# Cross-attention and mixture-of-experts kernel: another order of loads, splits and projections ahead of the loop

## The chip, the cores and the metric

The kernel runs on one core of a Trainium2 chip. The metric is the device time of one execution in microseconds. The profile is taken from one execution by the hardware profiler; its times count from the start of its span.

## The reference

The input x holds 16 batches of 256 tokens with 256 features, ctx the same. What is computed, in the reference's own terms:

```python
x = x + xattn(layernorm(x), ctx)        # 16 heads of 64; q, k, v, out projections with biases
n1 = layernorm(layernorm(x)) * g1 + b1n   # the block normalises its own input once more
y = n + self_attention(n1)              # n = layernorm(x); 16 heads of 16
out = x + y + moe(layernorm(y) * g2 + b2n)   # top 2 of 8 experts, capacity 1024, FFN 1024
```

Both softmaxes are exact, and the projections of the cross attention are done in three matmuls each: every f32 operand is split into a high part of type fp32r and the rest, and high x high, low x high and high x low are added.

## The kernel before

All queues are written out by hand: each engine has its own list of steps, and semaphores join them. Three stages follow one another: an opening ahead of the loop, a software-pipelined loop over the 16 batches (iterations 0 to 18, in which cross attention of batch i, projections of batch i+1, self attention of batches i-1 and i-2 and routing of batch i-3 lie side by side), and the experts. A step with the argument -1 is a step of the opening: it serves batch 0.

The opening, per engine and in its order:

- SyncE (SP) issues the DMAs: x and ctx of batch 0 (L1777, L1778), the weights Wq and Wk (L1784), thirteen small tensors, all counted by the one semaphore ld_small (L1785 to L1793), the weight Wv (L1795), x of batch 1 once the first layer norm is done (L1797), and then, after two waits, for pool_rest and for spare_ready (L1798, L1799), two tables and a block of zeros (L1801, L1802), Wo and the four weights of the self attention, counted by ld_self (L1804), and ctx of batch 1 (L1772). The weights go into buffers that are used for something else later (PN, Vx, PT).
- ScalarE (ACT) makes the high part of a weight in `split_hi` (L841: numbers 0, 1, 2 are Wq, Wk, Wv), transposed inputs in `T`, evicts projections of q with their bias (`q`, L857) and of v (`v`, L866), and does the exponentials (`x_exp`, L892). Its order is at L959 to L973.
- VectorE (DVE) makes the low parts (`split_lo`, L1107 and L1109; `T_lo`, L1180), the layer norm's statistics and application (`lnx_stats`, `lnx_apply`), scales the bias of q (L1354), evicts projections of k (`k`, L1189), and does row maxima (`x_max`, L1197) and reciprocals (`x_rec`, L1213). It also finishes spare_ids (L1352), which ends SyncE's wait. Its order is at L1344 to L1366.
- GpSimd (POOL) makes constants, waits for ld_small (L1608), finishes the layer norm of batch 1 (`rsqrt("x", 1)`, L1683), and then scales the first two exponentials (`norm_p`, L1657).
- TensorE (PE) runs the list of L702 to L716: transposes T, projections of q and k (`pe_qk`, twelve matmuls of 256 columns, two tiles of two heads each), of v (`pe_v`, six matmuls of 512 columns), and the scores of the first two pairs of heads (`pe_X1` with t = 0 and 1, L423).

Scores of a pair t need tile t of Q and of K, and `pe_qk` with n makes the tiles 2n and 2n+1; so t = 0 and t = 1 both need n = 0 alone. Projections share two PSUM banks in turn; `DENSE` gives each job its bank, and `Uses` counts how often a bank has been used by then: a job waits until the use before it in its bank has been evicted. On bank 1 the opening has T1, q1, k0, v00, k2, q3 in this order, on bank 0 T0, q0, k1, q2, v10, k3.

In iteration 0 the PE's list goes on with XT (L464, needs `norm_p`), v01, T, X1 with t = 2, and then `pe_biases` (L618 to L628, in iteration 0 alone), which waits for ld_small and for ld_self and multiplies the biases of v by Wo and by swo in twenty f32 matmuls; the DVE adds them up ahead of its further work (L1375, L1376).

Of the kernel before, what the change touches and what calls it, by code (L numbers as in the profile page):

```python
# [44 lines left out]
def xattn_moe(nc, x, ctx, Wq, bq, Wk, bk, Wv, bv, Wo, bo, swq, sbq, swk, sbk, swv, sbv, swo, sbo,  # L45
# [23 lines left out]
    with whole:  # L69
        def sem(name):  # L70
            return whole.enter_context(nc.semaphore(name))
# [109 lines left out]


        ld_w = [sem(f"ld_wt{k}") for k in range(3)]
        ld_small, ld_x, ld_c, ld_r = sem("ld_small"), sem("ld_x"), sem("ld_c"), sem("ld_r")
        w_hi, w_lo = sem("w_hi"), sem("w_lo")
        pool_consts, pool_rest = sem("pool_consts"), sem("pool_rest")
        zeroed = [sem("table0_zeroed"), sem("table1_spare")]
# [48 lines left out]
            ((wide(pt_flat), by_row(Wv.rearrange("m h d -> m (h d)"))),  # L236
             split(wide(pt_flat), [m[:, :, :] for m in Wvs])),
        ]
        SMALL = 13

        blk = whole.enter_context(nc.Block())

# [9 lines left out]
        class Chain:  # L252


            def __init__(self, eng, s, per, b, done=0):
                self.eng, self.s, self.at, self.per, self.n = eng, s, b * per, per, done
# [23 lines left out]
        class Uses:  # L280


            def __init__(self, order):
                self.order = order

            def there(self, i):
                return [job for job, off in self.order if 0 <= i + off < B]

            def upto(self, job, i):
# [12 lines left out]
        HI_JOBS = ("T0", "T1", "P2q", "P2k")  # L302
        dbank = {job: n % 2 for n, (job, _) in enumerate(DENSE)}
        D_USE = [Uses(DENSE[k::2]) for k in range(2)]
        D_HI = [Uses([u for u in DENSE[k::2] if u[0] in HI_JOBS]) for k in range(2)]
        ST_USE = Uses([("X0", 0), ("Y0", -2), ("X1", 0), ("Y1", -2), ("Y2", -2), ("X2", 0), ("Y3", -2), ("Y4", -2),
                       ("X3", 0), ("Y5", -2), ("Y6", -2), ("X4", 0), ("Y7", -2), ("X5", 0), ("X6", 0), ("X7", 0)])
# [77 lines left out]
        def pe_qk(pe, i, kind, n):  # L385
            b, job = i + 1, f"{kind}{n}"
            if not has(b):
                return
            wait_dense(pe, job, i)
            if n == 0:  # L390
                pe.wait_ge(*is_free("T0" if kind == "q" else "T1", i))
                if first(b):
                    pe.wait_ge(w_lo, 1 if kind == "q" else 2)
            pe_project(pe, job, *((Wqs, zT) if kind == "q" else (Wks, cT)), 2 * n)

        def pe_v(pe, i, n, half):
            b, job = i + 1 - half, f"v{n}{half}"
            if not has(b):
                return
            wait_dense(pe, job, i)  # L400
            if first(b):
                pe.wait_ge(w_lo, 3)
            for k in range(KD):
                last = three(pe, dense(job)[:, :], cT, Wvs, lambda m: m[:, k, n * P:(n + 1) * P],
                             lambda m: m[:, k, half * 512:(half + 1) * 512], k == 0, k == KD - 1)
            last.then_inc(dense_full[dbank[job]], 1)
# [4 lines left out]
        def pe_X1(pe, i, t):  # L411
            b = x1_batch(i, t)
            if not has(b):
                return
            if t % 2 == 0:
                pe.wait_ge(*is_free(f"q{t // 2}", b - 1))
                pe.wait_ge(*is_free(f"k{t // 2}", b - 1))
            for s in range(2):
                wait_before(pe, scores_free[s], S_USE[s].upto(f"X{t}", i))
            for q in range(TT):  # L420
                at = slice(q * P, (q + 1) * P)
                for s, rows in enumerate(ROWS):
                    last = pe.matmul(bank(Sn[s])[:, q, :], QT[rows, t, at], KT[rows, t, :], start=True, stop=True)  # L423
                    if q == TT - 1:
                        last.then_inc(scores_full[s], 1)
# [275 lines left out]
        def _(pe):  # L701
# [1 line left out]
            pe_T(pe, -1, 0)  # L703
            pe_T(pe, -1, 1)
            pe_qk(pe, -1, "q", 0)
            pe_qk(pe, -1, "q", 1)
            pe_qk(pe, -1, "k", 0)
            pe_X1(pe, -1, 0)
            pe_qk(pe, -1, "k", 1)
            pe_v(pe, -1, 0, 0)  # L710
            pe_X1(pe, -1, 1)
            pe_qk(pe, -1, "q", 2)
            pe_qk(pe, -1, "k", 2)
            pe_v(pe, -1, 1, 0)
# [121 lines left out]
        def _(act):  # L836
            def split_hi(tensors):
                for n in tensors:
                    act.wait_ge(ld_w[n], 16)
                    for src, h, _ in weight_parts[n][1]:  # L840
                        last = act.activation(h, src, ACT.Copy, scale=XS if n == 0 else 1.0)  # L841
                    last.then_inc(w_hi, 1)
# [8 lines left out]
            def q(i, n):  # L851
                b, job = i + 1, f"q{n}"
                if not has(b):
                    return
                act.wait_ge(*is_full(job, i))
                for j in range(2):
                    last = act.activation(QT[:, 2 * n + j, :], bank(dense(job))[:, j, :], ACT.Identity,  # L857
                                          bias=bqc[:, 2 * n + j:2 * n + j + 1])
                last.then_inc(dense_free[dbank[job]], 1)
# [19 lines left out]
            def x_exp(i, t):  # L879
                b = x1_batch(i, t)  # L880
                if not has(b):
                    return
                r = t % 2
                for s in range(2):
                    act.wait_ge(x_max_done, b * H + 2 * t + s + 1)
                    if t >= 2:
                        act.wait_ge(scoresT_full[s], ST_USE.upto(f"X{t - 2}", i))
                    elif has(i):
                        act.wait_ge(scoresT_full[s], ST_USE.upto(f"X{t + 6}", i))
                    h = 2 * t + s  # L890
                    for q in range(TT):
                        last = act.activation(PN[:, r, s, q, :], bank(Sn[s])[:, q, :], ACT.Exp, bias=nm[:, q, h:h + 1],  # L892
                                              accum_out=den[:, r, 2 * s + q:2 * s + q + 1])
                    last.then_inc(scores_free[s], 1)
# [64 lines left out]
            split_hi([0])  # L959
            T(-1, 0)  # L960
            T(-1, 1)
            split_hi([1])
            act.wait_ge(ld_small, 16 * SMALL)
            act.wait_ge(bq_scaled, 1)
            q(-1, 0)
            q(-1, 1)
            x_exp(-1, 0)
            split_hi([2])
            v(-1, 0, 0)
            x_exp(-1, 1)  # L970
            q(-1, 2)
            v(-1, 1, 0)
            q(-1, 3)  # L973
# [124 lines left out]
        def _(dve):  # L1098
# [3 lines left out]
            def split_lo(tensors):  # L1102
                for n in tensors:
                    dve.wait_ge(w_hi, n + 1)
                    for src, h, low in weight_parts[n][1]:
                        if n == 0:
                            last = dve.scalar_tensor_tensor(low, src, XS, f32(h), ALU.mult, ALU.subtract)  # L1107
                        else:
                            last = dve.tensor_tensor(low, src, f32(h), ALU.subtract)  # L1109
                    last.then_inc(w_lo, 1)  # L1110
# [19 lines left out]
            def lnx_stats(b):  # L1130
                if not has(b):
                    return
                dve.wait_ge(ld_x, b * 16 + 16)
                ln_stats("x", xt, b)

            def lnx_apply(b):
                if has(b):
                    ln_apply("x", xt, tn, b)
# [44 lines left out]
            def k(i, n):  # L1183
                b, job = i + 1, f"k{n}"
                if not has(b):
                    return
                dve.wait_ge(*is_full(job, i))
                for t in (2 * n, 2 * n + 1):
                    last = dve.tensor_scalar(KT[:, t, :], bank(dense(job))[:, t % 2, :], bkc[:, t:t + 1], None, ALU.add)  # L1189
                last.then_inc(dense_free[dbank[job]], 1)  # L1190
# [121 lines left out]
            def ranks(b, part):  # L1312
# [34 lines left out]
            T_lo(-1, 0)  # L1347
            T_lo(-1, 1)
            split_lo([1])
            dve.wait_ge(ld_small, 16 * SMALL)  # L1350
            dve.wait_ge(pool_rest, 1)
            dve.tensor_scalar(spare_ids, spare_ids, SPARE - 1, T, ALU.bitwise_and, ALU.bitwise_or)\  # L1352
               .then_inc(spare_ready, 1)
            dve.tensor_scalar(bqc[:, :], bqc[:, :], XS, None, ALU.mult).then_inc(bq_scaled, 1)  # L1354
            dve.wait_ge(bq_scaled, 1)
            lnx_stats(1)
            k(-1, 0)
            lnx_apply(1)
            x_max(-1, 0)
            k(-1, 1)  # L1360
            split_lo([2])
            x_rec(-1, 0)
            x_max(-1, 1)
            k(-1, 2)
            x_rec(-1, 1)
            k(-1, 3)  # L1366

            def body(i):
# [195 lines left out]
        def _(pool):  # L1564
# [27 lines left out]
            link(pool.memset(ones_b[:, :], 1.0))  # L1592
            pool.memset(macc[:, :], 0.0).then_inc(macc_ready, 1)
            link(pool.memset(Vs[:, :, :, :], 1.0))
            few = nm[:, 0, 0:E].bitcast(I32)
            link(pool.iota(few, pattern=[[-1, E]], base=E, channel_multiplier=0))
            link(pool.tensor_copy(desc[:, :], few))
            link(pool.memset(OY[:, 1, 0:E * C // P], 0.0))
# [155 lines left out]
        def _(sp):  # L1754
# [13 lines left out]
            def load_x(b):  # L1768
                sp.dma_start(xt[:, :, :], rows(x, b)).then_inc(ld_x, 16)
# [11 lines left out]
                    (dst, src), _ = weight_parts[n]  # L1781
                    sp.dma_start(dst, src).then_inc(ld_w[n], 16)

            load_weights(range(2))  # L1784
            for dst, src in ((bqc, bq), (bkc, bk), (bvc, bv)):  # L1785
                small(dst[:, :], src.rearrange("(t a) d -> (a d) t", a=2))
            small(bo_r[:, :], bo.partition_broadcast(P))
            small(sbo_r[:, :], sbo.partition_broadcast(P))
            for src, dst in ((sbq, sbqc), (sbk, sbkc), (sbv, sbvc)):
# [2 lines left out]
                small(dst[:, :], src.rearrange("(k p) -> p k", p=P))  # L1792
            small(wrs[:, :, :], wr.rearrange("(k p) e -> p k e", p=P))  # L1793
            assert count[0] == SMALL, count[0]
            load_weights([2])  # L1795
            sp.wait_ge(ln_done["x"], 1)
            load_x(1)  # L1797
            sp.wait_ge(pool_rest, 1)  # L1798
            sp.wait_ge(spare_ready, 1)  # L1799
            for a, ids in enumerate((no_ids, spare_ids)):  # L1800
# [140 lines left out]
```

## Time and profile before

| | |
|---|---|
| median of 3 runs | 1803.17 us (1802.67 to 1806.99) |
| profiled execution | 1802.7 us, span 1800.9 us |
| PE busy | 1627.3 us, 90% of the span |
| DVE, ACT, POOL busy | 56%, 50%, 52% of the span |
| opening: up to the first matmul of iteration 0 | 44.24 us |
| mean granted clock of PE | 0.955 |

The span is the part of the execution that the profiler's instructions cover; 1.8 us lie around it. Most of the time goes to the loop (about 44 to 1240 us and its end) and to the experts (from about 1440 us). In the strips of the page a digit is a fortieth of the span, 45 us, so that the whole opening is one digit.

### The profile page before, as it was taken

Reading aid. Unit: us, or ns where it says so; the run is one execution under the profiler, and the core shown is the slowest. Engines: PE = TensorE matmul, PEld = TensorE weight load, DVE = VectorE, ACT = ScalarE, POOL = GpSimd, SP = SyncE. Lnnn points to the kernel's source line nnn. Section 1 sums busy time; section 2 is a strip of 40 time slices with the busy share of each in tenths; the row PEclk is TensorE's granted clock in tenths of the full one; section 3 lists DMA queues with packets and bytes.
Section 4 is the critical chain, followed back from the end, with each engine's and each line's share of the span. In section 5 each row is a group of like instructions: output and inputs, shape, how many; then the busy total and the mean of one; then the engine's idle time right before and its main releaser. Section 6 shows DMA issues by size and latency. Waiting matters only on the chain.

```text
span 1800.9 us, 36075 instructions
## 1 busy us (share of the span) xinstructions
PE 1627.3 (90%) x11975; PEld 1270.3 (71%) x11975; DVE 1012.3 (56%) x2361; ACT 903.9 (50%) x2390; POOL 944.2 (52%) x1018
## 2 busy tenths in 40 slices
PE   5999999999999999999999999998854699999996
PEld 4766676676767666676766667675532699999996
DVE  3455466666656566566656656565442655555542
ACT  3554545545364554536464454635211566666652
POOL 3554455554545545464554546455112577777773
PEclk8999999999999999999999999999655799999998
DMA  5011212131120213122120312202120544444332
GB/s 160 19 51 38 77 31 72 39 87 58 42 76 30 70 29 94 40 60 76 30 70 29 87 34 68 71 21 72 37 64 19 178 98 98 98 93 91 57 45 24
DMA packets 125215, 114.03 MB, mean 63 GB/s; under 512 B 30272, under 2 KB 120256, under 8 KB 125120
## 3 DMA queue, kind: packets, MB, share of 16 engines
q1 hardware_dynamic: 108736, 95.93, 18.3%
q0 software_dynamic: 16384, 16.86, 5.7%
q8 instruction: 56, 0.92, 0.2%
q14 instruction: 39, 0.32, 0.1%
HBM read 69.89 MB, written 42.60 MB: 62 GB/s over the span
## 4 chain that ended last, share of the span: by engine, by line
PE 64%; DVE 12%; issue 8%; ACT 6%; POOL 5%; DMA 3%; SPq 2%; DVEq 0%; POOLq 0%; ACTq 0%
PE dense L545 7%; PE dense L355 5%; PE dense L347 5%; PE scores L423 5%; PE dense L348 4%; PE dense L349 4%; PE scoresT L464 4%; PE attn_out L501 4%; ACT P_rows L892 3%; PE scores L439 3%; POOL P_rows L1657 3%; DVE neg_max L1197 3%; PE attn_out L348 2%; PE attn_out L349 2%; PE attn_out L347 2%
## 5 line engine op out<-in xcount | busy, mean ns | idle before, releaser
L1657 POOL TENSOR_SCALAR P_rows<-P_rows,rcx 128x256 f32<-128x256 f32 x512 | 465.1, 924 | 358.6 <-DVE rcx L1213 358.6
L892 ACT ACTIVATE P_rows<-scores,neg_max 128x256 f32<-128x256 f32 x512 | 235.6, 478 | 158.3 <-DVE neg_max L1197 158.3
L1197 DVE TENSOR_REDUCE neg_max<-scores 128x2 f32<-128x512 f32 x256 | 164.9, 686 | 68.0 <-PE scores L423 67.1
L916 ACT ACTIVATE PT<-scoresT 128x512 f32<-128x512 f32 x256 | 139.7, 603 | 122.7 <-PE scoresT L481 120.6
L1205 DVE TENSOR_REDUCE self_neg_max<-scores 128x2 f32<-128x512 f32 x256 | 164.1, 683 | 53.0 <-PE scores L439 52.9
L1525 DVE TENSOR_TENSOR Hl<-hid,Hh 128x512 fp32r<-128x512 f32 x128 | 86.1, 693 | 136.2 <-ACT Hh L1073 136.2
L464 PE MATMUL scoresT<-ident,P_rows 128*128 128x128 f32 x1024 | 140.4, 281 | 23.3 <-ACT PT L916 22.3
L423 PE MATMUL scores<-KT,QT 64*128 64x256 f32 x1024 | 147.2, 406 | 13.2 <-ACT self_out_T L877 6.1
L464 PEld LDWEIGHTS scoresT<-ident,P_rows 128*128 128x128 f32 x1024 | 112.5, 142 | 51.2 <-issue 25.0
L501 PE MATMUL attn_out<-PT,Vx 128*64 128x256 f32 x1024 | 140.6, 396 | 0.9 <-DVE PT L1221 0.9
L1725 POOL DMA_INDIRECT out_rows<-ys,idx x64 | 114.5, 1789 | 49.5 <-DVE ys L1541 31.9
L423 PEld LDWEIGHTS scores<-KT,QT 64*128 64x128 f32 x1024 | 91.2, 189 | 46.8 <-issue 34.0
L545 PE MATMUL dense<-Wo,OT 128*128 128x256 f32 x512 | 123.7, 391 | 0.0
L1221 DVE COPY PT<-scoresT 128x512 f32<-128x512 f32 x144 | 97.1, 683 | 44.4 <-PE scoresT L464 44.4
L545 PEld LDWEIGHTS dense<-Wo,OT 128*128 128x128 f32 x512 | 94.3, 191 | 20.4 <-issue 5.6
L892 ACT ACTIVATION_READ_ACCUMULATOR P_rows<-scores,neg_max 128x1 f32 x512 | 107.5, 210 | 0.0
L1619 POOL DMA_INDIRECT slot_tokens<-tok_i,slot_u x64 | 64.3, 1005 | 81.2 <-DVE slot_u L1341 64.3
L901 ACT ACTIVATE PT<-scoresT 128x512 f32<-128x512 f32 x112 | 67.0, 598 | 63.3 <-PE scoresT L464 62.7
L907 ACT ACTIVATE OT<-attn_out 128x256 f32<-128x256 f32 x128 | 51.9, 406 | 93.2 <-PE attn_out L501 92.7
L1708 POOL DMA_INDIRECT Xg<-n_rows,idx x64 | 77.7, 1214 | 38.7 <-POOL idx L1705 27.0
L347 PE MATMUL dense<-inputs_T,Wk_hi 128*128 128x256 f32 x256 | 79.3, 310 | 16.4 <-DVE O L1245 13.1
L501 PEld LDWEIGHTS attn_out<-PT,Vx 128*64 128x64 f32 x1024 | 63.5, 137 | 40.5 <-issue 8.5
(246 smaller groups left out, 4379.4 us busy)
## 6 DMA issues: line engine op xcount, KB each, us to landing
self_q<-self_q_rows SPq DMA_DIRECT2D x64, 192.0 KB, 3.5
self_k<-self_k_rows SPq DMA_DIRECT2D x64, 192.0 KB, 4.1
self_q_rows<-q_parts_hi SPq DMA_DIRECT2D x64, 128.0 KB
self_k_rows<-k_parts_hi SPq DMA_DIRECT2D x64, 128.0 KB
w1s<-in_L_ffn_w SPq DMA_DIRECT2D x8, 1024.0 KB, 5.3
w2s<-in_L_ffn_w SPq DMA_DIRECT2D x8, 1024.0 KB, 7.6
xt<-in_x SPq DMA_DIRECT2D x16, 256.0 KB, 3.0
ct<-in_ctx SPq DMA_DIRECT2D x16, 256.0 KB, 2.7
```

What stands on the lines that cost most here:

```text
L347: pe.matmul(outp, a(lhs[0]), b(rhs[0]), start=start, stop=False)
L348: pe.matmul(outp, a(lhs[1]), b(rhs[0]), start=False, stop=False)
L423: last = pe.matmul(bank(Sn[s])[:, q, :], QT[rows, t, at], KT[rows, t, :], start=True, stop=True)
L464: last = pe.transpose(Sp[s][:, k * S + q * P:k * S + (q + 1) * P], PN[:, p % 2, s, q, k * P:(k + 1) * P], ident[:, :])
L501: last = pe.matmul(Op[0][rows, 0:S], Vx[:, k, 2 * p + s, :], PT[:, s, k * S:(k + 1) * S], start=k == 0, stop=k == TT - 1)
L545: last = pe.matmul(bank(dense("XOm"))[:, q, :], OT[:, t, q * P:(q + 1) * P], Wos[:, t, :], start=t == 0, stop=t == HT - 1)
L892: last = act.activation(PN[:, r, s, q, :], bank(Sn[s])[:, q, :], ACT.Exp, bias=nm[:, q, h:h + 1], accum_out=den[:, r, 2 * s + q:2 * s + q ...
L916: act.activation(PT[:, 2 + 2 * (u % 2) + s, :], Sp[s][:, :], ACT.Exp, scale=YS).then_inc(scoresT_free[s], 1)
L1197: dve.tensor_reduce(nm[:, :, 2 * t + s], bank(Sn[s]), AX_X, ALU.max, negate=True)\
L1205: dve.tensor_reduce(nmy[:, :, HT * s + t], bank(Sn[s]), AX_X, ALU.max, negate=True).then_inc(scores_free[s], 1)
L1657: last = pool.tensor_scalar(PN[:, t % 2, s, q, :], PN[:, t % 2, s, q, :], rcx[:, t % 2, 2 * s + q:2 * s + q + 1], None, ALU.mult)
L1725: pool.indirect_dma_start(out, bass.IndirectOffsetOnAxis(idx[k][:, q, 2:3], 0), ys[r][:, q, :], None, compute_op=ALU.add).then_inc(y_added ...
```

## The change

It orders the opening anew and leaves the loop and the experts as they are. SyncE issues Wv right behind Wk, then the biases of q and k with a semaphore of their own, then x of batch 1, and only then the other eleven small tensors. ACT and DVE split Wv right behind Wk, ahead of the first evictions. PE projects q0 and k0 and then has the scores of t = 0; q1, k1, the scores of t = 1 and v00 follow. The wait for ld_small moves down on ACT to just ahead of `v(-1, 0, 0)`, and on DVE to behind `k(-1, 2)`, where the finishing of spare_ids goes with it. The statistics of batch 1's x go from ahead of `k(-1, 0)` to behind `x_max(-1, 1)`. `Uses` gets a list of the opening's order, so that the counts for the banks fit it; a scratch list of GpSimd takes another tile.

```diff
@@ Uses
-            def __init__(self, order):
-                self.order = order
+            def __init__(self, order, head=None):
+                self.order, self.head = order, head
 
             def there(self, i):
+                if i < 0 and self.head is not None:
+                    return self.head
...
-        D_USE = [Uses(DENSE[k::2]) for k in range(2)]
+        HEAD = ("T0", "T1", "q0", "k0", "q1", "k1", "v00", "q2", "k2", "v10", "q3", "k3")
+        D_USE = [Uses(DENSE[k::2], [job for job in HEAD if dbank[job] == k]) for k in range(2)]
@@ tensor
             pe_T(pe, -1, 1)
             pe_qk(pe, -1, "q", 0)
-            pe_qk(pe, -1, "q", 1)
             pe_qk(pe, -1, "k", 0)
             pe_X1(pe, -1, 0)
+            pe_qk(pe, -1, "q", 1)
             pe_qk(pe, -1, "k", 1)
+            pe_X1(pe, -1, 1)
             pe_v(pe, -1, 0, 0)
-            pe_X1(pe, -1, 1)
             pe_qk(pe, -1, "q", 2)
@@ scalar
-            split_hi([1])
-            act.wait_ge(ld_small, 16 * SMALL)
+            split_hi([1, 2])
             act.wait_ge(bq_scaled, 1)
             q(-1, 0)
+            x_exp(-1, 0)
             q(-1, 1)
-            x_exp(-1, 0)
-            split_hi([2])
+            x_exp(-1, 1)
+            act.wait_ge(ld_small, 16 * SMALL)
             v(-1, 0, 0)
-            x_exp(-1, 1)
             q(-1, 2)
@@ vector
             split_lo([1])
+            dve.wait_ge(ld_qkb, 32)
+            dve.tensor_scalar(bqc[:, :], bqc[:, :], XS, None, ALU.mult).then_inc(bq_scaled, 1)
+            dve.wait_ge(bq_scaled, 1)
+            split_lo([2])
+            k(-1, 0)
+            x_max(-1, 0)
+            x_rec(-1, 0)
+            k(-1, 1)
+            x_max(-1, 1)
+            lnx_stats(1)
+            x_rec(-1, 1)
+            lnx_apply(1)
+            k(-1, 2)
             dve.wait_ge(ld_small, 16 * SMALL)
             dve.wait_ge(pool_rest, 1)
             dve.tensor_scalar(spare_ids, spare_ids, SPARE - 1, T, ALU.bitwise_and, ALU.bitwise_or)\
                .then_inc(spare_ready, 1)
-            dve.tensor_scalar(bqc[:, :], bqc[:, :], XS, None, ALU.mult).then_inc(bq_scaled, 1)
-            dve.wait_ge(bq_scaled, 1)
-            lnx_stats(1)
-            k(-1, 0)
-            lnx_apply(1)
-            x_max(-1, 0)
-            k(-1, 1)
-            split_lo([2])
-            x_rec(-1, 0)
-            x_max(-1, 1)
-            k(-1, 2)
-            x_rec(-1, 1)
             k(-1, 3)
@@ gpsimd
-            few = nm[:, 0, 0:E].bitcast(I32)
+            few = R[:, 0, 0:E].bitcast(I32)
@@ sync
-            load_weights(range(2))
-            for dst, src in ((bqc, bq), (bkc, bk), (bvc, bv)):
-                small(dst[:, :], src.rearrange("(t a) d -> (a d) t", a=2))
+            load_weights(range(3))
+            for dst, src in ((bqc, bq), (bkc, bk)):
+                sp.dma_start(dst[:, :], src.rearrange("(t a) d -> (a d) t", a=2), allow_slow_non_contiguous=True)\
+                    .then_inc(ld_qkb, 16)
+            sp.wait_ge(ln_done["x"], 1)
+            load_x(1)
+            small(bvc[:, :], bv.rearrange("(t a) d -> (a d) t", a=2))
...
-            load_weights([2])
-            sp.wait_ge(ln_done["x"], 1)
-            load_x(1)
             sp.wait_ge(pool_rest, 1)
             sp.wait_ge(spare_ready, 1)
```

## Rows read from the trace of the kernel before

**Rows 1.** The page: its head line.
```profile
span 1800.9 us, 36075 instructions
```

**Rows 2.** Chain that ended last, up to 75 us (start, us, what).
```profile
27.89 1.81 ACT Wv_hi L841
29.72 2.30 DVE Wv_lo L1109
...
35.05 1.36 PE scores L423 x7
```

**Rows 3.** Timeline of ACT and DVE in the opening (start, us, instruction, idle before).
```profile
10.79 1.91 ACT L841 ACTIVATE Wk_hi<-Vx 128x2048 fp32r<-128x2048 f32 x1
...
25.96 0.47 ACT L892 ACTIVATE P_rows<-scores,neg_max 128x256 f32<-128x256 f32 x1 [6.30 <-DVE neg_max L1197]
...
13.37 2.28 DVE L1109 TENSOR_TENSOR Wk_lo<-Vx,Wk_hi 128x2048 fp32r<-128x2048 f32 x1
17.73 0.20 DVE L1352 TENSOR_SCALAR self_out_T<-self_out_T 128x64 int32<-128x64 int32 x1 [2.07 <-DMA wrs<-in_L_ffn_wr]
...
23.10 0.85 DVE L1189 TENSOR_SCALAR KT<-dense,bkc 128x256 f32<-128x256 f32 x2
```

**Rows 4.** Timeline of POOL and of SP's queue, same columns.
```profile
32.20 3.64 POOL L1657 TENSOR_SCALAR P_rows<-P_rows,rcx 128x256 f32<-128x256 f32 x4 [7.83 <-DVE rcx L1213]
...
0.82 0.44 SPq L1769 DMA_DIRECT2D xt<-in_x  x1
...
1.81 0.47 SPq L1782 DMA_DIRECT2D P_rows<-in_L_xattn_Wq  x1
2.33 0.47 SPq L1782 DMA_DIRECT2D Vx<-in_L_xattn_Wk  x1
...
3.35 3.49 SPq L1756 DMA_DIRECT2D bkc<-in_L_xattn_bk  x1
...
18.01 0.97 SPq L1801 DMA_DIRECT2D slot_tokens<-self_out_T  x2
...
22.15 1.36 SPq L1804 DMA_DIRECT2D swo<-in_L_ffn_wo  x1
```

**Rows 5.** DMA issues up to 70 us: KB of each, us from issue to landing.
```profile
P_rows<-in_L_xattn_Wq SPq DMA_DIRECT2D x1, 1024.0 KB, 6.2
Vx<-in_L_xattn_Wk SPq DMA_DIRECT2D x1, 1024.0 KB, 8.2
...
swo<-in_L_ffn_wo SPq DMA_DIRECT2D x1, 256.0 KB, 7.4
...
bkc<-in_L_xattn_bk SPq DMA_DIRECT2D x1, 4.0 KB, 8.0
```

**Rows 6.** Timeline of PE: q0 and k0 (first, last), X1, XT, biases.
```profile
12.96 0.55 PE L347 MATMUL dense<-inputs_T,Wq_hi 128*128 128x256 f32 x1 [4.07 <-DVE inputs_T L1180]
...
15.45 0.42 PE L349 MATMUL dense<-inputs_T,Wq_hi 128*128 128x256 f32 x1
...
19.71 0.39 PE L347 MATMUL dense<-inputs_T,Wk_hi 128*128 128x256 f32 x1 [1.29 <-ACT QT L857]
...
21.12 0.28 PE L349 MATMUL dense<-inputs_T,Wk_hi 128*128 128x256 f32 x1
...
24.09 1.14 PE L423 MATMUL scores<-KT,QT 64*128 64x256 f32 x8 [2.69 <-DVE KT L1189]
...
44.24 1.03 PE L464 MATMUL scoresT<-ident,P_rows 128*128 128x128 f32 x8
...
48.09 3.72 PE L623 MATMUL attn_out<-Wo,self_neg_max 128*128 128x256 f32 x16
```

**Rows 7.** Stretches: length, busy us of PE, PEld, DVE, ACT, POOL, then clock, DMA share, GB/s.
```profile
24.00:28.00 4.00, 3.84 (x20) 3.25 (x20) 2.05 (x5) 2.04 (x9) 0.38 (x1) 0.67 1.08 376
...
189.20:192.30 3.10, 3.10 (x15) 1.97 (x12) 0.69 (x1) 0.96 (x2) 1.49 (x2) 0.50 0.01 3
```

**Rows 8.** Timeline of PE in iteration 3, at the start of that second stretch.
```profile
188.80 1.58 PE L464 MATMUL scoresT<-ident,P_rows 128*128 128x128 f32 x8 [1.61 <-ACT PT L916]
```

More of the change, by code:

```diff
@@ L183, in xattn_moe @@
         ld_w = [sem(f"ld_wt{k}") for k in range(3)]
-        ld_small, ld_x, ld_c, ld_r = sem("ld_small"), sem("ld_x"), sem("ld_c"), sem("ld_r")
+        ld_qkb, ld_small, ld_x, ld_c, ld_r = sem("ld_qkb"), sem("ld_small"), sem("ld_x"), sem("ld_c"), sem("ld_r")
         w_hi, w_lo = sem("w_hi"), sem("w_lo")
@@ L238, in xattn_moe @@
         ]
-        SMALL = 13
+        SMALL = 11
         blk = whole.enter_context(nc.Block())
```

## The prediction

> **What bounds the kernel now.** The change touches nothing but the opening and, through it, the first steps of iteration 0, so I read the profile from there. The page gives the span [rows 1]: 1800.9 us, in an execution of 1802.7 us, so 1.8 us lie around it; the median of the runs shown is 0.5 us above this execution. The loop and the experts keep their instructions and have no wait on a time of their own; all that they wait for is other work. So whatever the opening gives up moves everything behind it, and the prediction is about one number: how much sooner iteration 0 gets going.
>
> In the chain of waits the reader should see what fills the opening's middle: the first exponentials, then the split of Wv on ACT and after it on DVE, 27.89 to 32.02 us, and the second scores only at 35.05 [rows 2]. In the timeline of PE he should see the same from the other side [rows 6]: q0 runs 12.96 to 15.66, then q1 at the same pace until about 18.4, but k0 starts only at 19.71, since its bank waits for the eviction of q1, ACT's evictions wait for the scaled bias, and that stands on DVE behind the wait for all thirteen small tensors, ended by the last of them at 17.73 [rows 3]. The first scores come at 24.09, iteration 0 starts at 44.24 (XT), and its bias matmuls (L623) at 48.09 [rows 6]. This last one matters below: it is the first step that needs the loads of ld_self.
>
> **The change part by part.** No instruction is added or taken away in number: the same DMAs, splits, matmuls and evictions, one wait more on SP (passed at once, as ln_done of batch 0 is long set) and one split semaphore. So only positions count.
>
> *Wv ahead of the small tensors.* Wq lands at 1.81 + 6.2 = 8.0 and Wk at 2.33 + 8.2 = 10.5 [rows 4, 5]: 2.5 us for each megabyte behind another. Wv right behind them should land at 13.0. The bias of k, which is read element by element, landed at 3.35 + 8.0 = 11.35, 0.8 behind Wk [rows 4, 5]; behind Wv it lands at 13.8, and if its issue, which held SP for 3.49 us [rows 4], is held again until the queue has emptied behind Wv, 3.5 us after 13.0, at 16.5. I take 13.8, as the bytes ahead of it set its landing before, too.
>
> *Splits.* ACT ends Wk_hi at 12.70 [rows 3], takes Wv at 13.0 and with a like 1.9 us ends at 15.0. DVE ends Wk_lo at 15.65 [rows 3], scales the bias (0.2) and does Wv_lo in 2.3 us [rows 2] until 18.1. If the biases land at 16.5, all that follows on DVE is 0.8 later.
>
> *k0 behind q0.* q0's twelve matmuls run at 1.2 GHz: they start 0.21 us apart [rows 6]. k0 needs Wk_lo, 15.65, just as q0 ends, and at the same pace it ends at about 18.6. So Wv_lo, 18.1, is covered by k0 (with 0.5 us to spare; without that cover it would cost its 2.3 us). Eviction of k0 is 0.85, from its start to the first scores 1.0 us (23.10 to 24.09) [rows 3, 6]. First scores: 18.65 + 1.0 = 19.6, **4.5 us sooner** than 24.09.
>
> *From the first to the second scores.* Before, 24.09 to 35.05: 11 us. Now: scores to exponentials 1.87 us (24.09 to 25.96), four exponentials 1.93 (25.96 to 27.89) [rows 2, 3, 6]; so they end at 23.4. In the meantime PE does the first scores, q1 and k1: 1.1 + 2 x 1.4, if it runs at 2.4 GHz as k0 did in the trace (19.71 to 21.12, 0.12 us apart) [rows 6], so until 23.5. Second scores at 23.5, **11.5 us sooner**. The Wv split and v00 have left this stretch.
>
> *To iteration 0.* The second exponentials end at 23.5 + 1.87 + 1.93 = 27.3, v00's eviction (some 0.6, less than k0's 0.85 [rows 3]; now behind them on ACT and holding bank 1) at 27.9. Then k2, its eviction beside v10, q3 and k3, four times 1.4: iteration 0 can start at 33.5 instead of 44.24, **10.7 us sooner**. GpSimd has norm_p for XT queued behind the layer norm of batch 1, whose statistics now come behind the second maxima, at about 26; with 1 us for them and 1 for the rsqrt (estimates), norm_p runs 28 to 31.6 (3.64 [rows 4]): covered by 1.9 us. The eleven small tensors end some 3.5 us later than 17.73, at about 21; on ACT they are needed at 27.3, and GpSimd's wait for them is over by then too.
>
> *What is late next: ld_self.* The finishing of spare_ids moves on DVE from 17.73 [rows 3] to behind the eviction of k2: k2 ends at 29.3, its eviction at 30.2, spare_ids at 30.4, **12.7 us later than before**. On SP everything behind the wait for spare_ready goes with it: two tables, the zeros, Wo, four weights and ctx of batch 1. Before, the first of these was issued at 18.01 and the last weight landed at 22.15 + 7.4 = 29.55 [rows 4, 5], 18.5 us ahead of the bias matmuls at 48.09. Now the bias matmuls could start at 48.09 - 10.7 = 37.4. The load is 2 x 32 + 256 + 1024 + 4 x 256 = 2368 KB, 2.42 MB, 6.4 us at the 376 GB/s of a full stretch [rows 7]. Low bound: 6.4 us, landing at 36.9, no wait. High bound: as long as before, 29.55 - 18.01 = 11.5 us, with Wv and x of batch 1 ahead in the queue: 42.0. I take bytes plus a lead: x, ctx and Wq, 1.57 MB or 4.2 us at that rate, landed 7.2 us after the first issue (0.82 to 8.0 [rows 4, 5]), so 3.0 us of lead; 6.4 + 3.0 = 9.4, landing at 39.8. PE waits 2.4 us, and the bias matmuls start at 39.8: **8.3 us sooner**, not 10.7. ctx of batch 1 lands a little later and is needed 7 us later still.
>
> The Trainium skill (DMA: Bandwidth & Descriptors, Specifications) puts the fabric's ceiling at 435 GB/s, above the 376 of a full stretch of this trace [rows 7]; by it, as an estimate, the load would be 0.9 us shorter and the sum 0.9 us lower, and the measured rate decides.
>
> *The clock behind that wait.* In iteration 3 PE was idle for 1.61 us and then ran 3.1 us at a granted clock of 0.50 [rows 7, 8], its level of 1.2 GHz. A wait of 2.4 us just ahead of twenty dense matmuls may do the same: at half rate for some 3 us, PE loses 1.5 us. Bounds: 0, and 1.7 for a little longer. I take 1.5, since the row shows a shorter idle doing it.
>
> Sum: 8.3 - 1.5 = 6.8 us; 1802.7 - 6.8 = 1795.9, and as the runs' median stands 0.5 us above, **1796.0** rounded between them.
>
> **The rivals.** *Opening at 1.2 GHz.* The clock's rise between 18.4 and 19.7 followed 5.5 us of unbroken matmuls. Now there is the same work (q0, k0) but a pause of 1 us at 18.6, and in the trace PE fell back after the pause between k0 and the first scores (21.4 to 24.09 [rows 6]), so that 24 to 28 us had a mean clock of 0.67 [rows 7]. Should the rise be missed, the first scores, q1 and k1 take some 2.5 us more (2.7 instead of 1.4 for twelve matmuls), and all that follows with them: 1798.5. The Trainium skill (TensorE: Matmul & The Clock Gate, Part 1) says that the monitor runs freely and is not reset by a kernel's start, so that runs may differ in this; one execution here cannot show it.
>
> *The loads are there in time.* If the queue, empty by then, gives ld_self at the low bound, PE neither waits nor cools: the whole 10.7 us, 1792.0. For it speaks that nothing else is in the queue; against it the 7.2 us that the first 1.57 MB took.
>
> *Wv or the biases late.* ACT stands in order before q0's eviction until Wv is there, and DVE before k0's until Wv_lo is done. If Wv moved at half of Wk's pace and landed at 15.5, first scores and all behind lose the 2.5 us: 1798.5. For it: three megabytes in one queue; against it: 2.5 us for each, twice.
>
> *Slower.* spare_ready behind k2 is the mechanism, with PE at low clock all through the opening: q1, k1, v00, q2 and k2 at half rate end some 6 us later, spare_ids at 36.4; with the high bound of 11.5 the loads land at 48, where they are needed now; PE, long idle, then does its bias matmuls at half rate, 3 us more: 1806. It decides from spare_ids at about 36 on.
>
> *It moves nothing.* If iteration 0 were held by something that the opening doesn't set, the time stays at 1803; I see no such wait.
>
> **How the numbers follow.** Forecast (with or without the loss of clock behind the wait, 1794.4 to 1797.5): 0.52. Opening at 1.2 GHz: 0.18. Loads in time: 0.10. Wv late: 0.08. Slower: 0.07. Nothing: 0.05. Leaving out the last two and the ends of the others, the range is 1792.0 to 1800.5. About 0.3% is what a measurement of this kernel can tell from no change; that is 5.4 us, and faster means below 1797.8: nearly all of the forecast, all of the loads in time and a few of the rest, 0.63. Within: most of the two late cases, and nothing, 0.30. Slower: 0.07.
>
> **What would show it.** First scores at 19.6 and second at 23.5 confirm the reordering; a start of iteration 0 at 33.5 the opening's sum. spare_ids near 30 and an idle of 2 to 3 us in front of L623, ended by a DMA of ld_self, confirm the new wait; no idle there means that the loads came in time. A granted clock of 0.5 during L623 is the last term. If L623 starts before 38 or after 42, or if the loop from L623 to the end is longer or shorter by more than 2 us than now, the prediction is wrong in that step.

## The result, and the profile after

The changed kernel takes 1798.79 us in the median against 1803.17 before (17 runs each); the ratio is 0.9968, with a 95% interval of 0.9959 to 0.9977: 0.32% faster, 4 to 7 us. Single executions of either kernel differ by up to 10 us, so every verdict below goes by an interval or by times within one trace. The profiled execution took 1798.79 us, with this span on its page:

```profile
span 1797.0 us, 36076 instructions
```

The timeline of PE in the changed kernel, the lines that answer to [rows 6] (start, us, instruction, idle before it):

```profile
14.06 0.55 PE L351 MATMUL dense<-inputs_T,Wq_hi 128*128 128x256 f32 x1 [5.23 <-DVE inputs_T L1183]
...
16.90 0.55 PE L351 MATMUL dense<-inputs_T,Wk_hi 128*128 128x256 f32 x1
...
18.75 0.41 PE L353 MATMUL dense<-inputs_T,Wk_hi 128*128 128x256 f32 x1
18.96 0.31 PE L351 MATMUL dense<-inputs_T,Wk_hi 128*128 128x256 f32 x1
...
20.57 1.13 PE L427 MATMUL scores<-KT,QT 64*128 64x256 f32 x8 [1.06 <-DVE KT L1192]
...
24.70 1.14 PE L427 MATMUL scores<-KT,QT 64*128 64x256 f32 x8
...
34.87 1.03 PE L468 MATMUL scoresT<-ident,P_rows 128*128 128x128 f32 x8
...
37.66 1.13 PE L427 MATMUL scores<-KT,QT 64*128 64x256 f32 x8
42.47 5.38 PE L627 MATMUL attn_out<-Wo,self_neg_max 128*128 128x256 f32 x16 [3.68 <-DMA swo<-in_L_ffn_wo]
```

k0 follows q0 with no bank to wait for. The first scores come 3.5 us sooner than in [rows 6], the second 10.3, iteration 0 (L468) 9.4. Then the bias matmuls (L627) wait 3.68 us for the last weight of ld_self and take 5.38 instead of 3.72 us. They start only 5.6 us sooner, and the step behind them 4.0: 48.36 against 52.32. The spans differ by 3.9 us, but not because everything behind that step kept its length: from it to the last routing matmuls of batch 15 the changed kernel took 2.2 us less (1303.4 against 1305.6), and from there to the end 2.2 us more (445.2 against 443.0). In these two executions the two cancel.

Timeline of ACT, of DVE and of SP's queue, for [rows 3] and [rows 4], and last a line of the chain that ended last:

```profile
9.13 1.91 ACT L845 ACTIVATE Wq_hi<-P_rows 128x2048 fp32r<-128x2048 f32 x1 [7.03 <-DMA P_rows<-in_L_xattn_Wq]
...
16.87 2.29 DVE L1112 TENSOR_TENSOR Wv_lo<-PT,Wv_hi 128x2048 fp32r<-128x2048 f32 x1
19.54 0.88 DVE L1192 TENSOR_SCALAR KT<-dense,bkc 128x256 f32<-128x256 f32 x2 [0.38 <-PE dense L353]
...
31.60 0.18 DVE L1368 TENSOR_SCALAR self_out_T<-self_out_T 128x64 int32<-128x64 int32 x1
...
3.86 6.49 SPq L1790 DMA_DIRECT2D bkc<-in_L_xattn_bk  x1
...
31.87 0.82 SPq L1806 DMA_DIRECT2D slot_tokens<-self_out_T  x2
...
35.81 0.61 SPq L1809 DMA_DIRECT2D swo<-in_L_ffn_wo  x1
...
35.81 6.52 DMA swo<-in_L_ffn_wo
```

The low part of Wv ends at 19.16, before k0 is there for its eviction at 19.54: the split is covered, with 0.4 us to spare. spare_ids are finished at 31.78 instead of 17.93, SP's first issue behind them stands at 31.87, and the last weight lands at 42.33 (35.81 + 6.52), 10.5 us after it. Three stretches show the load, and what it did to PE (length, busy us of PE, PEld, DVE, ACT and POOL, then granted clock, DMA share, GB/s):

```profile
32.00:36.00 4.00, 4.00 (x35) 3.96 (x34) 0.93 (x3) 1.44 (x3) 4.00 (x6) 1.00 0.56 137
...
38.80:42.40 3.60, 0.00 (x0) 0.00 (x0) 1.53 (x3) 1.93 (x8) 0.00 (x0) 1.00 1.07 375
43.00:46.00 3.00, 3.00 (x8) 2.37 (x7) 0.00 (x0) 0.00 (x0) 0.00 (x0) 0.50 0.01 3
```

In the first 4 us, with the tables and the zeros ahead, the queue moved 137 GB/s; near its end it moved 375. PE stood idle for the last 3.68 us of the load, and then had a granted clock of 0.50, that is 1.2 GHz, for most of the bias matmuls.

### The profile page after: what moved, and what is told of

Its sections match the earlier page's. It is cut to its first block, busy times and chain, and to the rows that moved or that the text cites. A ratio compares the mean times of both kernels' runs of the same rounds, so it can differ in the third digit from the quotient of the medians.

```text
span 1797.0 us, 36076 instructions
## 1 busy us (share of the span) xinstructions
PE 1623.4 (90%) x11975; PEld 1267.2 (71%) x11975; DVE 1011.8 (56%) x2361; ACT 903.5 (50%) x2390; POOL 946.0 (53%) x1018
## 4 chain that ended last, share of the span: by engine, by line
PE 64%; DVE 12%; issue 8%; ACT 6%; POOL 5%; DMA 3%; SPq 1%; DVEq 0%; POOLq 0%; ACTq 0%
PE dense L549 7%; PE dense L359 5%; PE dense L351 5%; PE scores L427 5%; PE dense L352 4%; PE dense L353 4%; PE scoresT L468 4%; PE attn_out L505 4%; ACT P_rows L896 3%; PE scores L443 3%; POOL P_rows L1661 3%; DVE neg_max L1200 2%; PE attn_out L351 2%; PE attn_out L352 2%; PE attn_out L353 2%
## 5 line engine op out<-in xcount | busy, mean ns | idle before, releaser
L468 PE MATMUL scoresT<-ident,P_rows 128*128 128x128 f32 x1024 | 139.0, 279 | 23.2 <-ACT PT L920 22.2
L427 PE MATMUL scores<-KT,QT 64*128 64x256 f32 x1024 | 145.2, 401 | 11.6 <-ACT self_out_T L881 6.1
L468 PEld LDWEIGHTS scoresT<-ident,P_rows 128*128 128x128 f32 x1024 | 111.5, 141 | 51.2 <-issue 25.1
```

Source lines behind the costliest of these rows:

```text
L468: last = pe.transpose(Sp[s][:, k * S + q * P:k * S + (q + 1) * P], PN[:, p % 2, s, q, k * P:(k + 1) * P], ident[:, :])
```

## The experiments

Theory: the opening gains what the order promises, and spare_ids, moved behind k2, make the load of ld_self late; the wait and the clock that falls in it take 5.3 us of the gain (3.68 + 1.66). Rivals: the gain is lost in the loop anyway; the slow bias matmuls come from the traffic beside them; and, for the opening's start, Wv in the queue holds back Wq, which landed at 9.1 instead of 8.0.

**spare_ids early again.** One step moved on DVE, in the changed kernel:

```diff
             dve.wait_ge(bq_scaled, 1)
+            dve.wait_ge(pool_rest, 1)
+            dve.tensor_scalar(spare_ids, spare_ids, SPARE - 1, T, ALU.bitwise_and, ALU.bitwise_or)\
+               .then_inc(spare_ready, 1)
             split_lo([2])
...
             dve.wait_ge(ld_small, 16 * SMALL)
-            dve.wait_ge(pool_rest, 1)
-            dve.tensor_scalar(spare_ids, spare_ids, SPARE - 1, T, ALU.bitwise_and, ALU.bitwise_or)\
-               .then_inc(spare_ready, 1)
             k(-1, 3)
```

> The changed kernel, with spare_ids finished on DVE right behind the scaling of q's bias (it then waits for pool_rest alone) instead of behind the eviction of k2. Theory (the load of ld_self was made late by spare_ids, and its wait of 3.7 us let the clock fall for 1.7 us more): SP goes on at about 20, the weights land near 30, PE starts the bias matmuls right behind the scores of t = 2 (near 38.8 instead of 42.47) and they take 3.7 instead of 5.4 us; the span is 5.3 us shorter than the changed kernel's 1797.0, the time near 1793.4, about 9.5 us under the kernel before. Rival (the gain of the opening is taken back in the loop anyway, by another wait behind the biases): the bias matmuls start early, but the step behind them is no earlier, and the time stays within 1.5 us of 1798.8.

Measured: ratio to the kernel before 0.9942 (0.992 to 0.9964), median 1794.95 against 1803.93. The timeline of its ACT and PE:

```profile
8.12 1.91 ACT L845 ACTIVATE Wq_hi<-P_rows 128x2048 fp32r<-128x2048 f32 x1 [6.02 <-DMA P_rows<-in_L_xattn_Wq]
...
19.19 1.14 PE L427 MATMUL scores<-KT,QT 64*128 64x256 f32 x8 [1.11 <-DVE KT L1192]
...
36.28 1.14 PE L427 MATMUL scores<-KT,QT 64*128 64x256 f32 x8
37.34 3.72 PE L627 MATMUL attn_out<-Wo,self_neg_max 128*128 128x256 f32 x16
```

The bias matmuls follow the scores at once and take 3.72 us. (They start 1.5 us earlier than expected; 1.0 of this is Wq, which landed at 8.1 here.) The step behind them comes 6.8 us sooner than in the changed kernel (41.58 against 48.36), and the median is 3.8 us lower: the theory holds, its rival falls. Two limits belong to this. The interval overlaps that of the changed kernel by 0.0005; the run with the weights first, below, is clear of it. And the trace of this one execution does not show that the loop keeps the gain, since its stretch up to the last routing matmuls is 4.6 us longer than in the changed kernel's (1308.0 against 1303.4); that rests on the times of several executions.

**The same position alone.** The kernel before, with only spare_ids moved behind `k(-1, 2)`:

```diff
-            dve.wait_ge(pool_rest, 1)
-            dve.tensor_scalar(spare_ids, spare_ids, SPARE - 1, T, ALU.bitwise_and, ALU.bitwise_or)\
-               .then_inc(spare_ready, 1)
             dve.tensor_scalar(bqc[:, :], bqc[:, :], XS, None, ALU.mult).then_inc(bq_scaled, 1)
...
             k(-1, 2)
+            dve.wait_ge(pool_rest, 1)
+            dve.tensor_scalar(spare_ids, spare_ids, SPARE - 1, T, ALU.bitwise_and, ALU.bitwise_or)\
+               .then_inc(spare_ready, 1)
             x_rec(-1, 1)
```

> The kernel before, with one thing alone: spare_ids finished behind the eviction of k2, as in the change. Theory (this position costs by itself): spare_ids end near 40.5, the weights of ld_self land some 10.4 us later at 51, the bias matmuls start at 51 instead of 48.09 and run at the lower clock for 1.7 us more: 4 to 5 us slower than the kernel before, near 1807.5. Rival (the load is quicker where nothing else is in the queue, 6.4 us and no more): they land at 47, and the time is that of the kernel before.

Measured: ratio 1.0026 (1.0014 to 1.0038), 2.5 to 6.9 us slower; median 1809.38 against 1803.93. Its timeline:

```profile
9.25 1.91 ACT L841 ACTIVATE Wq_hi<-P_rows 128x2048 fp32r<-128x2048 f32 x1 [7.15 <-DMA P_rows<-in_L_xattn_Wq]
...
24.66 1.94 PE L423 MATMUL scores<-KT,QT 64*128 64x256 f32 x8 [2.45 <-DVE KT L1189]
...
49.02 1.13 PE L423 MATMUL scores<-KT,QT 64*128 64x256 f32 x8
53.42 6.44 PE L623 MATMUL attn_out<-Wo,self_neg_max 128*128 128x256 f32 x16 [3.27 <-DMA swo<-in_L_ffn_wo]
```

A wait of 3.27 us and bias matmuls that are 2.7 us slower. The position costs by itself, in a kernel whose opening is else untouched. The bias matmuls start later than the 51 expected: Wq landed 1.2 us later here, and PE was at the lower clock already for the first scores (1.94 instead of 1.14 us), which adds to this one execution.

**PE kept busy through the wait.** In the changed kernel, sixteen matmuls ahead of the wait, whose result the bias matmuls overwrite:

```diff
+            for t in range(16):
+                pe.matmul(Op[1][:, :], Wks[0][:, 0, 0:P], Wks[0][:, 0, 0:512], start=True, stop=True)
             pe.wait_ge(ld_small, 16 * SMALL)
             pe.wait_ge(ld_self, 80)
```

> The changed kernel, with sixteen extra matmuls of 512 columns on PE ahead of the wait for ld_self; their result is overwritten by the bias matmuls. They fill the idle time of 3.7 us and no more. Theory (the lost clock is a term of its own, caused by the idle): the bias matmuls still start near 42.5, but take 3.7 instead of 5.4 us, and the time is 1.7 us less, near 1797.1. Rival (the bias matmuls are slow because of the DMA traffic that lands beside them): they take 5.4 us still, and the time is that of the changed kernel or a little more.

Timeline of its PE, then the stretches of the filling and of the bias matmuls:

```profile
39.28 3.92 PE L625 MATMUL attn_out<-Wk_hi 128*128 128x512 f32 x16
43.03 3.66 PE L629 MATMUL attn_out<-Wo,self_neg_max 128*128 128x256 f32 x16
...
1355.91 0.17 PE L616 MATMUL dense<-mask_totals,ones_b 128*128 128x16 bf16 x1
```

```profile
39.30:43.00 3.70, 3.70 (x18) 2.92 (x17) 1.59 (x3) 1.93 (x8) 0.00 (x0) 1.00 1.07 375
43.10:46.70 3.60, 3.60 (x18) 3.19 (x18) 0.00 (x0) 0.00 (x0) 0.00 (x0) 1.00 0.04 15
```

With the same load landing beside the filling, the bias matmuls keep a clock of 1.00 and take 3.66 us. The idle is the cause of the 1.66 us. The other traces agree: the six without an idle there have 3.66 to 3.72 us, the three with one of 3.3 to 3.7 us have 5.38, 5.38 and 6.44. In the time the gain does not show: ratio 0.9971 (0.9957 to 0.9985), that of the changed kernel, so the expected 1797.1 is not confirmed; 1.7 us are 0.1%, less than these intervals part. Nor can a single trace show it. The last matmuls of the routing of batch 15, at 1355.91 above, come 1308.7 us behind the first matmul after the biases (47.2), in the changed kernel 1303.4 (1351.77 - 48.36), in the kernel before 1305.6 (1357.91 - 52.32), and in the run with the weights first, below, 1299.8 (1343.48 - 43.7). That stretch is the same code in all of them.

**The biases of q and k ahead of Wv.**

```diff
-            load_weights(range(3))
+            load_weights(range(2))
             for dst, src in ((bqc, bq), (bkc, bk)):
...
+            load_weights([2])
```

> The changed kernel, with the biases of q and k issued ahead of Wv instead of behind it; bk's issue then holds back that of Wv by some 3.5 us. Wq landed 1.1 us later in the changed kernel than in the one before (9.1 against 8.0). Theory (Wv in the queue takes a share of the transfer engines from Wq and Wk): Wq lands at 8.0 again, and the first scores come at about 19.5 instead of 20.57, if Wv lands by 13.5. Rival (it differs from one execution to another): Wq lands as late as 9.1 again, or the other runs of this set with Wv at the same place show 8.0.

Measured: ratio 0.9981 (0.9966 to 0.9995). Timeline of its ACT and PE:

```profile
8.35 1.91 ACT L845 ACTIVATE Wq_hi<-P_rows 128x2048 fp32r<-128x2048 f32 x1 [6.26 <-DMA P_rows<-in_L_xattn_Wq]
11.12 1.91 ACT L845 ACTIVATE Wk_hi<-Vx 128x2048 fp32r<-128x2048 f32 x1
15.21 1.91 ACT L845 ACTIVATE Wv_hi<-PT 128x2048 fp32r<-128x2048 f32 x1 [2.17 <-DMA PT<-in_L_xattn_Wv]
...
20.45 1.14 PE L427 MATMUL scores<-KT,QT 64*128 64x256 f32 x8 [1.48 <-DVE KT L1192]
```

Wq lands at 8.3, which taken alone would speak for the theory. But with Wv at its changed place it landed at 8.1 in the run with spare_ids early, and at 9.25 in the run above whose loads are those of the kernel before. The rival holds: Wq's landing differs from one execution to another. Wv behind it is not needed for a late landing, nor does it always bring one; whether it makes one likelier, three traces without it and six with it cannot tell. This order is no better: Wv comes 2.2 us after ACT could take it.

**The old order of projections**, q0, q1, k0, in the run with spare_ids early:

```diff
-        HEAD = ("T0", "T1", "q0", "k0", "q1", "k1", ...
+        HEAD = ("T0", "T1", "q0", "q1", "k0", "k1", ...
             pe_qk(pe, -1, "q", 0)
+            pe_qk(pe, -1, "q", 1)
             pe_qk(pe, -1, "k", 0)
             pe_X1(pe, -1, 0)
-            pe_qk(pe, -1, "q", 1)
...
             q(-1, 0)
-            x_exp(-1, 0)
             q(-1, 1)
+            x_exp(-1, 0)
```

> The run with spare_ids early, with the old order of projections on PE and of evictions on ACT: q0, q1, k0, then the scores of t = 0. Loads and splits stay as changed. Theory (the order of projections is worth the time of one projection, and after the loads that all of the opening follows it): k0 waits for the eviction of q1, the first scores come 2 to 2.5 us later than with the new order, as counted from the landing of Wq (11.1 us behind it with spare_ids early), the second scores and the bias matmuls as much. Rival (Wv's split on DVE covers it, since it ends at 18 anyway): under 1 us later.

Timeline of its ACT and PE:

```profile
9.53 1.91 ACT L845 ACTIVATE Wq_hi<-P_rows 128x2048 fp32r<-128x2048 f32 x1 [7.43 <-DMA P_rows<-in_L_xattn_Wq]
...
22.94 1.13 PE L427 MATMUL scores<-KT,QT 64*128 64x256 f32 x8 [1.06 <-DVE KT L1192]
...
40.88 3.72 PE L627 MATMUL attn_out<-Wo,self_neg_max 128*128 128x256 f32 x16
```

Counted from Wq's landing, the first scores come at 13.4 against 11.1 in the run with spare_ids early, the bias matmuls at 31.35 against 29.2. The other traces with the new order have their first scores at 11.4 to 11.8, since PE's pace rises later in k0 there, or behind it. So the order is worth about 2 us (1.7 to 2.3), near what the theory had. The time, 0.993 (0.9913 to 0.9946), cannot part 2 us, and shows no loss.

In the kernel before, the first scores came 16.1 us behind Wq's landing (24.09 - 8.02), 2.7 more than here with the same order of projections. About 1.0 of this is k0's earlier start, with q's bias there in time and a clock that rose within q1. The other 1.7 are a hold that the prediction's account of the opening does not name: k0 was done at 21.4, but DVE evicted it only at 23.10 [rows 3], because the statistics of batch 1's x stood ahead of it and waited for that x to land, as DVE's timeline of the kernel before shows:

```profile
22.15 0.75 DVE L1115 BATCH_NORM_STATS2 ln_st<-xt 128x6 f32<-128x256 f32 x2 [4.15 <-DMA xt<-in_x]
```

The change moves them behind `x_max(-1, 1)`. So the first scores gained from three moves, of which the order of projections is one.

**The old place of the split**, with Wv still loaded early, in the run with spare_ids early:

```diff
-            split_hi([1, 2])
+            split_hi([1])
...
             x_exp(-1, 0)
+            split_hi([2])
             q(-1, 1)
...
-            split_lo([2])
             k(-1, 0)
...
             k(-1, 1)
+            split_lo([2])
             x_max(-1, 1)
```

> The run with spare_ids early, with the split of Wv put back behind the first exponentials on ACT and behind the eviction of k1 on DVE; loads and the order of projections stay as changed. Theory (the split lies on the path there, and is covered by k0 where the change puts it): first scores as with spare_ids early, 11.1 us behind the landing of Wq; the second maxima wait for the low part of Wv, v00 too; iteration 0 starts 2.8 us later, and if the clock falls in the pause, up to 2 us more. Rival (only the early load matters, the split's place does not): iteration 0 starts within 1 us of the run with spare_ids early, counted from the landing of Wq.

Timeline of its ACT, DVE and PE, then two stretches:

```profile
8.11 1.91 ACT L845 ACTIVATE Wq_hi<-P_rows 128x2048 fp32r<-128x2048 f32 x1 [6.02 <-DMA P_rows<-in_L_xattn_Wq]
...
25.31 2.29 DVE L1113 TENSOR_TENSOR Wv_lo<-PT,Wv_hi 128x2048 fp32r<-128x2048 f32 x1 [0.52 <-ACT Wv_hi L845]
...
19.68 1.13 PE L427 MATMUL scores<-KT,QT 64*128 64x256 f32 x8 [1.06 <-DVE KT L1193]
...
27.75 0.47 PE L351 MATMUL dense<-Wv_hi,inputs_T 128*128 128x512 f32 x1 [2.80 <-DVE Wv_lo L1113]
...
37.86 1.03 PE L468 MATMUL scoresT<-ident,P_rows 128*128 128x128 f32 x8
```

```profile
24.00:27.70 3.70, 0.94 (x8) 0.50 (x6) 3.19 (x4) 2.00 (x3) 0.00 (x0) 1.00 1.08 368
27.70:31.00 3.30, 3.25 (x12) 2.87 (x13) 2.21 (x8) 2.45 (x9) 1.01 (x3) 0.62 0.35 123
```

Iteration 0 starts 29.75 behind Wq's landing against 25.4 (33.49 - 8.12) with the split ahead: 4.4 us later. Of these, 0.5 are there at the first scores already, ahead of the moved split, as the pace rose later in k0 here. From the first scores on it is 3.9 us: 2.8 are PE's pause for Wv's low part, and the rest mostly the clock that falls in it (0.62). Measured ratio 0.9967 (0.9956 to 0.9977): with spare_ids mended and the split put back, the time is that of the changed kernel. Of the two parts of the new order that were put back alone, the split's place is the larger; the early loads of Wv and of the biases were not tried alone.

**The weights ahead of the wait.** In the changed kernel, Wo and the four weights issued ahead of `spare_ready`, with spare_ids left late:

```diff
             sp.wait_ge(pool_rest, 1)
+            for dst, src in ((Wos, Wo.rearrange("h d n -> (h d) n")), (swqs, swq), (swks, swk), (swvs, swv), (swos, swo)):
+                sp.dma_start(dst[:, :, :], by_row(src)).then_inc(ld_self, 16)
             sp.wait_ge(spare_ready, 1)
...
-            for dst, src in ((Wos, Wo.rearrange("h d n -> (h d) n")), (swqs, swq), (swks, swk), (swvs, swv), (swos, swo)):
-                sp.dma_start(dst[:, :, :], by_row(src)).then_inc(ld_self, 16)
```

> The changed kernel with spare_ids left late, but with Wo and the four weights issued ahead of SP's wait for spare_ready instead of behind it. Theory (the cost came only from those weights standing behind that wait in SP's queue): no wait ahead of the bias matmuls, they start right behind the scores of t = 2, take 3.7 us, and the time is that of the run with spare_ids early, 1794 to 1795. Rival (spare_ids late costs by something else also, as by the tables or ctx of batch 1 that stay behind the wait): a wait is left, or shows later in iteration 0, and the time is 1797 or more.

Timeline of its ACT, PE and SP's queue, and its DMA issue of the last weight (KB, us to landing):

```profile
9.60 1.91 ACT L845 ACTIVATE Wq_hi<-P_rows 128x2048 fp32r<-128x2048 f32 x1 [7.50 <-DMA P_rows<-in_L_xattn_Wq]
...
38.41 1.14 PE L427 MATMUL scores<-KT,QT 64*128 64x256 f32 x8
39.48 3.72 PE L627 MATMUL attn_out<-Wo,self_neg_max 128*128 128x256 f32 x16
...
20.11 0.47 SPq L1805 DMA_DIRECT2D Wo<-in_L_xattn_Wo  x1
...
22.56 0.67 SPq L1805 DMA_DIRECT2D swo<-in_L_ffn_wo  x1
32.57 0.82 SPq L1808 DMA_DIRECT2D slot_tokens<-self_out_T  x2
...
swo<-in_L_ffn_wo SPq DMA_DIRECT2D x1, 256.0 KB, 6.9
```

Ratio 0.9939 (0.9924 to 0.9954): 8 to 14 us faster than the kernel before, clear of the changed kernel's interval. spare_ids are as late as in the change (the tables go at 32.57), and no loss by it is seen: the cost came from the weights behind that wait in SP's queue. This version is clearly faster than both kernels; the one with spare_ids early has nearly the same ratio.

## Why the prediction came out as it did

Forecast 1796.0 with a range of 1792.0 to 1800.5; measured 1798.79, a gain of 4.4 us between the medians and 5.8 by the ratio, where 7.2 were forecast. The time lies in the range, but above the 1794.4 to 1797.5 that the prediction gave its forecast alone. The sign and the mechanism came out, the new wait and the clock behind it included. By the prediction's own sign one step is wrong: the bias matmuls were to start between 38 and 42, and they start at 42.47. Two terms were too small, Wq's landing and the load of ld_self.

*Opening.* The working took Wq's landing as fixed at 8.0. Counted from that landing, the forecast was 11.6 for the first scores, 15.5 for the second, 25.5 for iteration 0; the trace has 11.4 (20.57 - 9.13), 15.6 and 25.7. In absolute time the three come 1.0 to 1.3 us later than forecast, and 1.1 of this is the landing. In nine executions the start of Wq's split lies between 8.0 and 9.6, for either order of loads (8.0, 9.25 and 8.35 without Wv behind it, 9.1, 8.1, 9.4, 9.5, 8.1 and 9.6 with it): one execution's landing was taken for a constant.

*ld_self.* "6.4 + 3.0 = 9.4" was the mis-sized term: first issue to landing took 10.5 us, within the bounds of 6.4 and 11.5. The bytes at 376 GB/s take 6.4 us, so the lead was 4.0 and not the 3.0 of the loads at the kernel's start. That small tables and a block of zeros stood ahead does not explain it. In the run with the weights first they stand behind, and from Wo's issue to the last landing it still takes 9.35 us (20.11 to 22.56 + 6.9) for 2.10 MB, which are 5.6 us at 376 GB/s: a lead of 3.8. What it consists of stays open. The Trainium skill (DMA: Bandwidth & Descriptors, Specifications) has 435 GB/s as the fabric's ceiling. The last 3.6 us of the load ran at 375 here, so the sum by the measured rate was the nearer one, though too low itself.

*The wait and the clock.* 2.4 us were forecast, 3.68 measured; the clock's loss 1.5, measured 1.66 (5.38 - 3.72). That the idle does it, and not the traffic, is shown by the run that kept PE busy.

In all, 39.8 was forecast for the bias matmuls and 42.47 measured: 1.1 from Wq, 1.1 from the load, 0.4 up to SP's first issue, 0.1 from the landing to PE's start. Together with the clock that is 6.8 - 2.7 - 0.2 = 3.9. That the two profiled spans differ by just this is luck in part, as 2.2 us less in the loop and 2.2 more behind it cancel.

*Rivals.* "The loads are there in time" did not come true in the change, but its 10.7 us were a sound price: where the loads are in time, the ratios give 10.5 and 11.0 us. "Opening at 1.2 GHz" did not occur in the changed kernel's profile, whose pace rises at 18.96, within k0. The Trainium skill (TensorE: Matmul & The Clock Gate, Part 1) says that the monitor is not reset by a kernel's start. That executions differ in the rise agrees with it: in the run with spare_ids early q0 starts at 13.05 and the pace rises at 17.1, in the changed kernel at 14.06 and 18.96, and in the run with PE kept busy q0 starts at 14.33 and all of k0 runs at the lower pace. "Slower" was the right mechanism for what was lost, and alone it does make the kernel slower. "Wv late" fell: ACT waited 0.47 us for it.

What no run settles is why Wq's landing and the loop's last stretch differ between executions. The longer executions are those with the lower mean granted clock: in 26 executions of the kernel before, recorded with the first four experiments, the two go together with a correlation of -0.84 (1800.3 us at 0.962, 1808.56 at 0.954). What makes that clock differ stays open.

## What to carry to other kernels

When a small step is moved down its engine's list, look for the semaphore that it raises and at everything queued behind the wait for it: here one 0.2 us instruction on DVE held two megabytes of loads on SP. Order the loads by when they are needed, ahead of any wait that they don't depend on; that mended the change without touching the compute engines. And an idle on PE just ahead of dense matmuls is priced with the clock that falls in it: here 1.66 us on top of a wait of 3.68.

## What the runs showed of the hardware

The landing of a first megabyte, issued at 1.81 us in each execution, moved between about 8.0 and 9.6 us with the same queue ahead of it. The issue of a 4 KB bias (that of k) read element by element held SP's queue for 3.49 us in the kernel before and for 6.49 us with one more megabyte ahead of it. Its end follows Wq's landing, wherever that lies: in the three traces with Wq and Wk ahead it is 1.1 to 1.2 us before it, in the six with Wv ahead too 1.2 us behind it.

And the profile's clock column reads 1.00 at the start of the opening, as in this stretch of the kernel before (columns as in [rows 7]):

```profile
14.00:15.00 1.00, 1.00 (x6) 1.00 (x6) 1.00 (x1) 0.00 (x0) 0.00 (x0) 1.00 0.68 70
```

In it q0's matmuls start 0.21 us apart, k0's later 0.12 us [rows 6], as many columns each: PE's pace changed between them, and the column did not. There, the spacing of the matmuls tells the clock.
